# Channels' factors on GpSimd, line sums on TensorE, and new orders in a four-layer kernel on eight cores

## The edit

- In chunks 2 to 7 the channels' factors RBT are formed by GpSimd in two steps, in place of one step on VectorE.
- The constants are written in chunks 0 and 2 only; `row_factors` writes 4 rows of each quarter and leaves the constants' row in the bank.
- Chunk 6 runs `layer0` ahead of `row_factors`.
- At the first layer's end VectorE takes the squares of the second half too, with sums in the same instructions; the work on WPC comes behind the sums, and the own images of pair 1 are turned ahead of those of pair 0. `add_shift` stands between the halves of pair 0.
- In the third layer the sums of pair 0 over lines and columns are formed by TensorE (`line_products`, jobs rw and rh) and gathered by VectorE; orders of `JOBS` and of VectorE change; jobs b2 and two entries of `BUSY` (unused matmuls) are gone.
- In the last stage `modulator(2)` comes ahead of `variance(1)`.

```diff
@@ -79,11 +79,12 @@
         ("s1", 1, 2), ("ein2", 0, None), ("s2", 0, 0), ("ein3", 0, None), ("ein", 1, 1), ("m0a", 0, 0), ("ein1", 1, None),
         ("s2", 1, 2), ("m0b", 0, 3), ("ein2", 1, None), ("m1p", 0, None), ("m1a", 0, 0), ("ein3", 1, None), ("m1b", 0, 3),
         ("m0a", 1, 2), ("op", 0, None), ("m0b", 1, 1), ("oa", 0, 0), ("m1p", 1, None), ("m1a", 1, 2), ("ob", 0, 3),
-        ("m1b", 1, 1), ("op", 1, None), ("b2", 0, None), ("oa", 1, 2), ("c2", 0, 3), ("ob", 1, 1), ("yu", 0, 0), ("yl", 0, None),
-        ("c2", 1, 2), ("t", 0, 3), ("yt", 0, None), ("yu", 1, 1), ("yl", 1, None), ("c3", 0, 3), ("t", 1, 2),
-        ("yt", 1, None), ("l3", 0, None), ("c3", 1, 3), ("l3q", 0, None))
-
-BUSY = {(0, 0): (1, 3), (1, 0): (0, 3), (1, 1): (2, 3)}
+        ("m1b", 1, 1), ("op", 1, None), ("rw", 0, None), ("oa", 1, 2), ("c2", 0, 3), ("rh", 0, None), ("ob", 1, 1),
+        ("yu", 0, 0), ("t", 0, 3), ("yl1", 0, None), ("c2", 1, 2), ("yl2", 0, None), ("yt", 0, None), ("yu", 1, 1),
+        ("yl1", 1, None), ("c3", 0, 3), ("yl2", 1, None), ("t", 1, 2), ("l3c", 0, None), ("yt", 1, None),
+        ("l3g", 0, None), ("c3", 1, 3), ("l3q", 0, None))
+
+BUSY = {(0, 0): (1, 3)}
 
 WARM = 17
 UNIT = {(job, s): u for job, s, u in JOBS}
@@ -320,8 +321,23 @@
                 v = X[:, ch % XRING, CHUNK // 2:CHUNK]
                 nc.gpsimd.tensor_tensor(SQ[:, ch % 2, CHUNK // 2:CHUNK], v, v, ALU.mult).then_inc(sem("pool_squared"), 1)
 
-            for ch in range(ACT_WHOLE, NCH):
-                half_squares(ch)
+            def both_channels(ch):
+
+                pool.wait_ge(sem("means_set"), ch + 1)
+                pool.wait_ge(sem("relu_mm"), ch - 1)
+                pool.wait_ge(sem("rows_ready"), ch)
+                nc.gpsimd.tensor_scalar(RBT[:, ch % 2, :].rearrange("p (n t) -> p n t", t=2),
+                                        MEAN0[:, ch % 2, :].rearrange("p (n o) -> p n o", o=1).to_broadcast([P, P, 2]),
+                                        BATCH1[:, XCH * C:XCH * C + 1], None, ALU.mult).then_inc(sem("mean_rows"), 1)
+                pool.wait_ge(sem("mean_rows"), ch - 1)
+                nc.gpsimd.tensor_tensor(RBT[:, ch % 2, :], RBT[:, ch % 2, :], BATCH1[:, 0:XCH * C], ALU.add
+                                        ).then_inc(sem("rows_ready"), 1)
+
+            half_squares(ACT_WHOLE)
+            for ch in range(2, NCH):
+                both_channels(ch)
+                if ch + 3 < NCH:
+                    half_squares(ch + 3)
             nc.gpsimd.memset(BANDS[:, LINED_AT:LINED_AT + LINED], 0.0).then_inc(sem("bands_zeroed"), 1)
 
             pool.wait_ge(sem("mhalf_set"), 1)
@@ -402,12 +418,11 @@
                 nc.scalar.activation(R[:, 0:1024], unit(2), ACT.Relu,
                                      accum_out=xs[:, 0, NCH - 1:NCH]).then_inc(sem("relu_done"), 1)
 
-            def last_squares(u):
-                act.wait_ge(*((sem("last_relu"), 1) if u else (sem("relu_done"), NCH)))
-                act.wait_ge(sem("relu_sq"), NCH - 1 + u)
-                n = NCH - 1 + u
-                nc.scalar.activation(JUNK[:, 0:1024], R[:, 1024 * u:1024 * (u + 1)], ACT.Square,
-                                     accum_out=xs[:, 1, n:n + 1]).then_inc(sem("relu_sq"), 1)
+            def last_squares():
+                act.wait_ge(sem("relu_done"), NCH)
+                act.wait_ge(sem("relu_sq"), NCH - 1)
+                nc.scalar.activation(JUNK[:, 0:1024], R[:, 0:1024], ACT.Square,
+                                     accum_out=xs[:, 1, NCH - 1:NCH]).then_inc(sem("relu_sq"), 1)
 
             def copy_rows(ch):
                 act.wait_ge(sem("ct_mm"), ch + 1)
@@ -455,8 +470,7 @@
                 relu_squares(ch)
             copy_rows(NCH - 1)
             last_relu()
-            last_squares(0)
-            last_squares(1)
+            last_squares()
 
             nc.scalar.preload_act_table_set("silu_and_others")
 
@@ -618,6 +632,8 @@
             def means(ch):
                 if ch >= 1:
                     dve.wait_ge(sem("ctb_ready"), ch)
+                if ch >= 4:
+                    dve.wait_ge(sem("rows_ready"), ch - 1)
                 STT(MEAN0[:, ch % 2, :], mean_sq(ch)[:, 0, :], -1.0,
                     R64[:, ch % 2, :].rearrange("p (n t) -> p n t", t=2)[:, :, 0], ALU.mult, ALU.mult
                     ).then_inc(sem("mean_ready"), 1)
@@ -691,7 +707,6 @@
                 mean_sums(ch)
                 column_sums(ch)
                 normalised_sums(ch)
-                both_channels(ch)
 
 
             dve.wait_ge(sem("kc_loaded"), 16)
@@ -706,20 +721,20 @@
             TS(CBR[:, :], ident, BC[:, CB:CB + 1], 0.5 * (H + W - 1) / scale, ALU.mult, ALU.mult).then_inc(sem("taps_set"), 1)
             link(TS(WPC[:, :], WT[:, WPI, :], BC[:, LG:LG + 1], None, ALU.mult))
             TT(CEN[:, :], ident, meanm, ALU.subtract).then_inc(sem("cen_set"), 1)
+
+
+            half = R[:, 1024:2048]
+            dve.wait_ge(sem("relu_mm"), NCH)
+            dve.wait_ge(sem("relu_sq"), NCH - 1)
+            TS(half, unit(3), 0.0, 0.0, ALU.max, ALU.add, accum_out=xs[:, 0, NCH:NCH + 1]).then_inc(sem("last_relu"), 1)
+            dve.wait_ge(sem("last_relu"), 1)
+            link(STT(out=SQ[:, 0, 0:1024], in0=half, scalar=1.0, in1=half, op0=ALU.mult, op1=ALU.mult,
+                     accum_out=xs[:, 1, NCH:NCH + 1]))
+            dve.wait_ge(sem("relu_sq"), NCH)
+            nc.vector.tensor_reduce(small[:, 0:2], xs[:, :, :], AX.X, ALU.add).then_inc(sem("bnsum_ready"), 1)
             dve.wait_ge(sem("wpc_mm"), 1)
             cp(WPC[:, :], ps[:, 0, 0:P])
             TT(PB2[:, :], ps[:, 1, 0:1], BC[:, PB:PB + 1], ALU.add).then_inc(sem("wpc_ready"), 1)
-
-
-
-            half = R[:, 1024:2048]
-            dve.wait_ge(sem("relu_mm"), NCH)
-            dve.wait_ge(sem("relu_sq"), NCH - 1)
-            TS(half, unit(3), 0.0, None, ALU.max).then_inc(sem("last_relu"), 1)
-            dve.wait_ge(sem("last_relu"), 1)
-            link(nc.vector.tensor_reduce(xs[:, 0, NCH:NCH + 1], half, AX.X, ALU.add))
-            dve.wait_ge(sem("relu_sq"), NCH + 1)
-            nc.vector.tensor_reduce(small[:, 0:2], xs[:, :, :], AX.X, ALU.add).then_inc(sem("bnsum_ready"), 1)
             dve.wait_ge(sem("bn_mm"), 1)
             link(TS(small[:, 8:10], ps[:, 4, 0:2], 1.0 / (B * W * C), None, ALU.mult))
             link(STT(out=small[:, 3:4], in0=small[:, 8:9], scalar=small[:, 8:9], in1=small[:, 9:10], op0=ALU.mult,
@@ -807,16 +822,24 @@
             def raw_sums(s, middle):
 
                 v = XBS[:, s, :].rearrange("p (h w) -> p w h" if middle else "p (h w) -> p h w", h=H)
-                if s == 0:
-                    dve.wait_ge(sem("sums_zero"), 1)
                 nc.vector.tensor_reduce(sums[:, s, 1, W * middle:W * (middle + 1)], v, AX.X, ALU.add
                                         ).then_inc(sem("raw_sums"), 1)
 
+            def gather_sums():
+
+                dve.wait_ge(sem("sums_zero"), 1)
+                dve.wait_ge(sem("line_mm"), 2)
+                nc.vector.tensor_reduce(sums[:, 0, 1, :], ps[:, 7, 0:8 * W].rearrange("p (n t) -> p n t", t=4), AX.X, ALU.add
+                                        ).then_inc(sem("raw_sums"), 1)
+
+            def line_means(s):
+                v, f = sums[:, s, :, :], gm[:, NS + s, :]
+                dve.wait_ge(sem("raw_sums"), 3 if s else 1)
+                link(TS(v[:, 1, :], v[:, 1, :], 1.0 / W, f[:, 0:1], ALU.mult, ALU.subtract))
+
             def line_sums(s):
 
                 g, v, f = rows(G(s)), sums[:, s, :, :], gm[:, NS + s, :]
-                dve.wait_ge(sem("raw_sums"), 2 * (s + 1))
-                link(TS(v[:, 1, :], v[:, 1, :], 1.0 / W, f[:, 0:1], ALU.mult, ALU.subtract))
                 link(TS(v[:, 1, :], v[:, 1, :], f[:, 3:4], float(W), ALU.mult, ALU.mult))
                 dve.wait_ge(sem("normed1"), s + 1)
                 TT(v[:, 0, H:H + W], v[:, 1, H:H + W], g[:, H - 1, :], ALU.subtract)
@@ -869,23 +892,24 @@
             add_x2(0)
             second_scaled(1)
             stats_x2(0)
-            raw_sums(0, 0)
+            add_second(1)
             factors(1, 0)
-            add_second(1)
+            gather_sums()
+            line_means(0)
             norm(1, 0, G(0))
-            raw_sums(0, 1)
+            line_sums(0)
             add_x2(1)
             stats_x2(1)
-            line_sums(0)
+            raw_sums(1, 0)
             factors(1, 1)
-            raw_sums(1, 0)
+            raw_sums(1, 1)
             norm(1, 1, G(1))
-            raw_sums(1, 1)
-            line_sums(1)
             for j in range(2):
                 add_x3(0, j)
                 stats_x3(0, j)
             stats(2, 0)
+            line_means(1)
+            line_sums(1)
             factors(2, 0)
             norm(2, 0, G4(0))
             for j in range(2):
@@ -1061,8 +1085,8 @@
                 if ch == 0:
                     pe.wait_ge(sem("ctc_ready"), 1)
                     pe.wait_ge(sem("p3_loaded"), 16)
```

(67 more changed lines are left out.)

## The computation

```python
# layer 0, over the whole batch (batch norm): A = group_norm(x)
A1 = einsum('noi,bint->bont', P1, A)
A3 = einsum('noi,bin->bon', P3, A.mean(-1))
x = relu(A1 + 0.1 * A3[..., None])
xn = (x - mean(x, (0, 2, 3))) * rsqrt(var(x, (0, 2, 3)) + 1e-5); out = xn * gamma + beta
# layer 1: six dense layers with silu, a product over rows and columns, four more dense with residuals, two at the output
# layer 2
y = conv3x1(x, W) + b
g = (y.sum(axis=3, keepdims=True) + y.sum(axis=2, keepdims=True) - y) / scale
out = relu(g + x)
# layer 3: q, ctx, gates = x @ Wf + bf; three depthwise convolutions with gelu, gated and summed;
# x_out = layer_norm(q * (ctx_all @ Wh + bh)) * gamma + beta; out = x_out @ Wp + bp
```

## Where the time went without the edit

| | |
|---|---|
| median of 3 runs | 226.4 us (223.94 to 226.46) |
| profiled execution | 226.66 us, its slowest core's span 224.6 us |
| spans of the eight cores | 219.0 to 224.6 us, granted clock 0.979 to 0.996 |
| TensorE busy | 195.6 us (87%) in 3082 matmul instructions |
| VectorE busy | 151.1 us (67%) |
| ScalarE busy | 109.4 us (49%) |
| GpSimd busy | 24.9 us (11%) |
| chain that ended last | TensorE 58%, VectorE 13%, ScalarE 11%, issue 11%, DMA 4%, GpSimd 1% |

### Profiler output for the unedited kernel

The page is one execution under the profiler, slowest core; times in us unless marked ns, Lnnn a source line. Parts: engine busy times, 40 slices in busy tenths (PEclk is TensorE's granted clock), DMA queues, the critical chain, the costliest instruction groups (busy, mean ns, idle before and its releaser), DMA issues.

```text
span 224.6 us, 7414 instructions; the slowest of 8 cores (219.0 to 224.6 us)
## 1 busy us (share of the span) xinstructions
PE 195.6 (87%) x3082; PEld 120.4 (54%) x3082; DVE 151.1 (67%) x274; ACT 109.4 (49%) x152; POOL 24.9 (11%) x24
## 2 busy tenths in 40 slices
PE   5798799998959799789899996989889999998891
PEld 5564455564535488525544342464435999973330
DVE  2239888998899363667207798987667448887633
ACT  2134678886964780797434753000436312124462
POOL 0000123315000000000000002000037000001042
PEclk9999999999996999999969999999999999999997
DMA  5997345299100000000000999920000000000013
GB/s 74 321 295 269 121 168 188 70 261 340 66 0 4 3 0 0 1 3 3 3 6 0 306 290 318 363 128 3 0 0 3 3 7 3 6 3 0 1 50 140
DMA packets 3632, 21.45 MB, mean 96 GB/s; under 512 B 528, under 2 KB 784, under 8 KB 2064
## 3 DMA queue, kind: packets, MB, share of 16 engines
q1 hardware_dynamic: 3600, 20.98, 29.1%
HBM read 19.93 MB, written 1.05 MB: 93 GB/s over the span
## 4 chain that ended last, share of the span: by engine, by line
PE 58%; DVE 13%; ACT 11%; issue 11%; DMA 4%; POOL 1%; DVEq 0%; ACTq 0%; SPq 0%; POOLq 0%
PE ps L1008 58%; DMA WORK<-xall 4%; ACT WORK L465 3%; ACT WORK L370 2%; DVE WORK L614 1%; DVE st L736 1%; POOL gm L334 1%; ACT R L396 1%; DVE WORK L762 1%; DVE PAIRS L596 1%; DVE CSUM L646 1%; ACT JUNK L409 1%; DVE XBS L830 1%; ACT R L564 1%; DVE WORK L785 1%
## 5 line engine op out<-in xcount | busy, mean ns | idle before, releaser
L1008 PE MATMUL ps<-WORK,WT 64*64 64x512 f32 (+1 forms) x256 | 44.6, 623 | 4.3 <-ACT WORK L465 2.1
L465 ACT ACTIVATE WORK<-ps,BC 128x1024 f32<-128x1024 f32 x24 | 26.1, 1113 | 20.3 <-PE ps L1008 20.2
L1008 PE MATMUL ps<-BANDS 64*64 64x128 f32 x960 | 27.5, 270 | 0.3 <-issue 0.2
L1008 PEld LDWEIGHTS ps<-BANDS 64*64 64x64 f32 x960 | 26.7, 132 | 1.6 <-issue 1.5
L1008 PEld LDWEIGHTS ps<-WORK,WT 64*64 64x64 f32 (+1 forms) x256 | 13.1, 141 | 24.7 <-issue 24.4
L614 DVE TENSOR_TENSOR WORK<-WORK,R 128x2048 f32<-128x2048 f32 x8 | 18.3, 2288 | 1.9 <-ACT R L386 1.9
L1008 PE MATMUL ps<-WORK,P 64*64 64x256 f32 x256 | 17.4, 407 | 1.9 <-ACT R L396 1.0
L646 DVE TENSOR_REDUCE CSUM<-WORK 128x32 f32<-128x2048 f32 x8 | 18.2, 2276 | 0.0
L1008 PE MATMUL ps<-WORK,SHARE 128*32 128x256 f32 x256 | 15.9, 382 | 1.7 <-DMA WORK<-xall 1.3
L396 ACT ACTIVATE R<-ps 128x2048 f32<-128x2048 f32 x7 | 13.2, 1879 | 6.2 <-PE ps L1008 5.9
L1008 PE MATMUL ps<-WT,KC 128*128 128x256 f32 x56 | 14.3, 390 | 0.5 <-DVE LS L930 0.5
(11 more groups left out here) (155 smaller groups left out, 286.6 us busy)
## 6 DMA issues: line engine op xcount, KB each, us to landing
WORK<-xall SPq DMA_DIRECT2D x7, 1024.0 KB, 6.9
BANDS<-band SPq DMA_DIRECT2D x1, 3584.0 KB, 26.6
BANDS<-band SPq DMA_DIRECT2D x1, 2560.0 KB, 17.5
BANDS<-band SPq DMA_DIRECT2D x1, 1536.0 KB, 9.7
WT<-wmats SPq DMA_DIRECT2D x1, 1344.0 KB, 12.8
WORK<-xall SPq DMA_DIRECT2D x2, 512.0 KB, 7.5
XOWN<-xown SPq DMA_DIRECT2D x1, 1024.0 KB, 11.7
out<-WORK SPq DMA_DIRECT2D x4, 256.0 KB, 2.2
```

Of the source, the lines that this page charges most:

```text
L465: nc.scalar.activation(dst, unit(unit_of(job, s)), ACT.Silu, bias=BC[:, bias:bias + 1]).then_inc(out_of(job, s)[0], 1)
L1008: return nc.tensor.matmul(o, lhsT, rhs, start=start, stop=stop)
```

## Expected

With TensorE and VectorE relieved, ScalarE, about 6.4 us a chunk, was to limit the first layer's chunks. Gains of 1.6 + 1.2 + 1.0 + 0.5 + 0.2 = 4.5 us off 226.4 gave 222.2 us, range 218.8 to 225.8.

## Measured

Change in run time: +2.6%.

The changed kernel took 231.18 us (median of 4 runs, 229.63 to 231.88) against 225.59 us: ratio 1.0255, 95% interval 1.0209 to 1.0301. It is slower.

The account below looks back on a forecast made before the run.

Parts of the forecast that it names:

- The step on chunk 6: First layer, chunk 6: `layer0` ahead of `row_factors` fills part of TensorE's 2.42 us wait for the sums; 1.2 us gained.
- The step on the chunks before: First layer: constants off TensorE, factors off VectorE, GpSimd has room; ScalarE then limits; 0.4 us for each of four chunks, 1.6 us.
- The third layer, put at zero: Third layer: faster GpSimd power and saved fillers, eaten by 3.9 us of line products, the 1.89 us column sum and contexts; zero.
- The 1.0 us for the squares on VectorE: First layer's end: second half's squares, joined with the sum on VectorE instead of queueing on ScalarE, end about 1.0 us earlier.
- The 0.5 us for earlier statistics: First layer's end: statistics of the first half start while TensorE still turns the second; 0.5 us gained.
- The last stage, 0.2 us: Last stage: the variance moved behind a modulator gives 0.2 us.
- The way named to the other side: Third layer: without fillers TensorE idles some 2 us twice, its clock falls; with first-layer gain halved, 227.5 us.
- The chance of 0.06 for a slower kernel: Whole kernel: chance given to slower, beside 0.43 for faster by over 2% and 0.51 for within 2%.

## Looking back

### Why the prediction was wrong

The forecast was 222.2 us, a gain; the kernel took 231.2 us, a loss of 5.6 us. The work that was counted as saved is gone from the trace, but the change left TensorE waiting in places where the counted work had kept it busy, and put two steps where they hurt others.

**Main cause: TensorE waits and loses its clock.** Without the constants, TensorE stood for 2.28 us ahead of chunk 6 and 2.64 us ahead of chunk 7 of the first layer. The granted clock of the slowest core was then 0.62 and 0.50 while it ran the 32 matmuls behind each wait, that is, mostly or wholly the lower of its levels, 1.2 GHz in place of 2.4 GHz; they took 3.05 and 3.69 us in place of 1.96 us. With eight unused matmuls in each of the two waits and nothing else altered, the kernel took 227.84 instead of 231.18 us, and the last two chunks 13.0 instead of 15.6 us. These fillers do more than undo the change, as the same stretch took 14.2 us before, where the clock fell on six of the eight cores too. The same happened at the end of the third layer: contexts placed ahead of the second spread leave 1.91 us of waiting before the second pair's coefficients, and the queries, contexts and gates behind it took 8.80 us in place of 1.96 + 5.39 us on the slowest core. From the last norm to the end the median core needed 59.5 us against 58.1 us; with the contexts moved back, and the factors and the line products put right in the same run, 58.2 us. On the median core these two places make 1.4 + 1.4 = 2.8 us of the loss, the largest part; line products read out of order make 2.0 us, a collision between GpSimd and VectorE ahead of chunk 5 a net 1.0 us, the order of the third layer 0.4 us, and 1.0 us was gained at the first layer's end. The time is that of the slowest of eight cores, so a dip that comes on some cores can count in full.

**The step on chunk 6.** The prediction gave 1.2 us for `layer0` ahead of the sums there. It saw that the wait for the relu of the chunk before remained, and still took the gain. In the kernel before that relu ended at 66.42 us (64.54 + 1.88) and TensorE's sums began at 67.35 us, so at most 0.9 us could be had. Nothing was gained: the wait fell from 2.42 to 2.28 us, the one ahead of chunk 7, at most 1.87 us before, became 2.64 us on six of the eight cores, and the stretch from the relu of chunk 5 to that of chunk 7 grew from 14.2 to 15.6 us. The 0.63 us of constants, counted as saved in six chunks, had been cover for these waits: with them back in every chunk the stretch took 13.0 us. The new order also carried the slow clock to VectorE: its means of chunk 7 wait for the copied row factors of chunk 6, which now stood behind the slow `layer0`, and on six of the eight cores it waited 1.1 to 1.9 us for them, where it had not waited before. Nor did the order gain at full clock: on the two cores of the kernel before on which the clock held, the stretch took 12.6 us, and with the waits filled it took 13.0 us in the changed kernel and 12.9 us with the other causes undone as well.

**The step on the chunks before.** The prediction said that GpSimd has room for the factors, and gave 1.6 us for four chunks. The room was there; the order was overlooked. The factors (0.92 and 0.73 us) push GpSimd's half squares back, from 0.2 us to 2.1 us behind the start of VectorE's column sums, under its small sum of means and columns, which then took 1.58 us instead of 0.22 us in three chunks. Up to the relu of chunk 5 the median core took 55.1 us against 54.1 us before. With the factors on VectorE it took 53.4 us, and with the squares ahead of the factors 53.1 us, so of the 1.6 us forecast 0.7 to 1.0 us is there once the collision is gone. Not in every chunk, though: from the column sums of chunk 3 to those of chunk 4 the median core took 6.89 us before, 6.90 us with the factors on VectorE and 6.96 us with the squares first. In the kernel before, the factors on GpSimd alone made 228.4 us out of 225.6 us. On two cores of the changed kernel, the slowest among them, the clock also fell behind the late sum (0.70 from 55 to 60 us), and up to the relu of chunk 5 they took 57.2 us. The Trainium skill ("GPSIMD Engine Reference", section "Key points") says that GpSimd shares its SBUF interfaces with VectorE and contends with instructions that have two SBUF inputs or run in a two-port mode. The traces agree for the small sum, whose two inputs are both in SBUF, beside GpSimd's squares, while the column sums, with one input, stay at 2.28 us beside the same squares in the kernel before. Beside GpSimd's one-input step of 0.93 us the small sum kept its 0.22 us.

**The third layer, put at zero.** The line products were priced at 3.9 us from matmuls that read in order. They took 2.02 + 3.75 us: the second set reads single elements 128 bytes apart. The gathering waited for it, and from the first layer's sums to the first norm of the third layer the kernel took 58.1 us against 56.1 us. Read in order, the set took 2.03 us and the kernel 228.85 us. The Trainium skill ("SBUF — State Buffer", section "Door 1: The DMA port swizzle") says that accesses within one 16-byte line run at full bandwidth and that each one to a new line pays; the two sets agree, as the first reads four neighbours at a time. The same passage of the Trainium skill says that any non-contiguous PSUM access slows matmuls significantly. Here the write in steps of 16 bytes took 2.03 us against 2.02 us, and the measurement decides. From the first norm to the last this layer was 0.4 us longer than before; with the contexts back behind the spread it was 1.0 us shorter.

**The end of the first layer.** The 1.0 us for the squares on VectorE was right: 3.8 us became 2.8 us between the last relu and the sums. The 0.5 us for earlier statistics did not come: the first two statistics start earlier, but the coefficients' matmul stands behind the turning of pair 1 and a filler in TensorE's order, and from the sums to the second pair's norm of the second layer the median core took 15.5 us against 15.4 us.

**The last stage, 0.2 us.** No run isolates the modulator's new place. With the contexts moved back and this place kept, the stage took 58.2 us against 58.1 us: no gain is seen.

**The way named to the other side** was the right mechanism: idle TensorE, falling clock, 227.5 us. It looked for it only in the third layer, where the contexts did show it and the taps did not (1.65 us of waiting, 5.5 us of taps), and missed the two waits in the first layer that the rows already pointed to. The chance of 0.06 for a slower kernel was far too low, and 227.5 us was still 3.7 us short of what was measured.

With the factors on VectorE, the products in order, the contexts behind the spread and the two waits filled, what is left of the change takes 223.58 us, 0.7% faster than the kernel before.

### What to carry to other kernels

Work taken off TensorE is a gain only where TensorE is what the others wait for. Where it waits itself, count how long it then stands, and price the matmuls behind that wait at the lower clock, on the slowest core. And before a step moves to another engine, look at what that engine runs behind it, and under which step of the first engine it lands. A matmul's price holds for its reading order as well as its shape.

### What the runs showed of the hardware

- Waits of 2.28 and 2.64 us of TensorE, between bursts of 1 to 5 us, were followed by the lower clock on most cores; one wait of 1.91 us at the end of the third layer was followed by it on six of the eight cores of the changed kernel. Whether it came differed by core.
- Eight matmuls of float32, 128 columns, identity weights (16 instructions), took 2.02 us when their moving operand came as four neighbours at a time, and 3.75 us as single elements 128 bytes apart, at the same granted clock. Steps of 16 bytes in their PSUM output cost nothing (2.03 us).
- VectorE's two-input step of 32 columns took 1.58 us when it met GpSimd's two-input product of 1.90 us, and ended with it; beside GpSimd's tensor_scalar of 0.93 us it took its usual 0.22 us.
- A tensor_scalar of VectorE with one float32 input in SBUF, 0.35 us in the kernel before, took 1.61 us in the changed kernel beside GpSimd's memset of 2.12 us:

```profile
75.30 2.12 POOL L341 MEMSET BANDS<- 128x2432 f32 x1
...
76.03 1.61 DVE L716 TENSOR_SCALAR WT<-WT 128x384 f32<-128x384 f32 x1
```
